# A graph network in one launch: edge lists without overlap, comparisons in halves, one more load slot, and closing work in pieces

### What is the reference?

```python
S = lambda h, w=1: segment_sum(w * h[src], dst, N)
deg  = segment_sum(ones, dst, N)           # 1 + deg with self loops
# L0: two SAGE layers
h = relu(S(x) / max(deg, 1) @ W1l.T + b1l + x @ W1r.T)
x = layernorm(x + S(h) / max(deg, 1) @ W2l.T + b2l + h @ W2r.T)
# L1: GCN to 64 and relu, then linear to 128;  L2: two GCN layers
x = layernorm(x + relu(gcn(x, W_conv, b_conv)) @ W_lin + b_lin)
x = layernorm(x + gcn(relu(gcn(x, W1, b1)), W2, b2))
# L3: three layers of three weighted hops
h = x
for l in range(3):
    out, z = h @ W[l, 0], h
    for k in (1, 2, 3):
        z = S(z, dinv[src] * edge_weight * dinv[dst])
        out = out + z @ W[l, k]
    h = relu(layernorm(h + out + bias[l]) * gamma[l] + beta[l])
return layernorm(x + h)
```

### Which lines change?

The lists of counts overlapped by 13 or 14 chunks of 128 edges at each border, and each kept only its own destinations; now each begins where the one before ends, and keeps what lies up to one column group beyond its own (`reach`). A list of n chunks is n scatters: 143, 353, 286 and 91 become 143, 340, 272 and 77. Of the first list, 53 scatters move from behind the branch to ahead of it, and `place(1)` from behind the flag to ahead of `summed(2)`. The first list waits for 12 cleared pieces of the matrix in place of 8. The degree walk's comparison of 21 x 128 elements for each tile becomes two. `raw` gets a fifth slot. The last stage's `post` of a group is cut into `post`, `last_layer` and `finished`, one step of the schedule apart.

```diff
+REACH = [min(c + 1, len(WHOLE.dense)) for c in CUTS[1:]]
-         for i, (chunk0, chunk1) in enumerate(((0, 143), (130, 483), (469, 755), (741, CHUNKS)))]
+         for i, (chunk0, chunk1) in enumerate(((0, 143), (143, 483), (483, 755), (755, CHUNKS)))]
-RAW = 4
+RAW = 5
+        raw.append(f_dst_flat.bitcast(BF16)[:, 0:UNIT * 512])
...
             pool.wait_ge(lanes_ready, 1)
-            wait_zeroed(pool, zeroed_counts, ZQ, 4 * CUTS[1])
+            wait_zeroed(pool, zeroed_counts, ZQ, 4 * REACH[0])
             for i in range(AHEAD_OF_ROWS):
                 scatter(0, i)
...
+            for i in range(AHEAD_OF_ROWS, LISTS[0].lane):
+                scatter(0, i)
 
             def fast():
-                for i in range(AHEAD_OF_ROWS, LISTS[0].lane):
-                    scatter(0, i)
                 for which in range(1, NC):
                     pool.wait_ge(lanes_ready, which + 1)
-                    wait_zeroed(pool, zeroed_counts, ZQ, 4 * CUTS[which + 1])
+                    wait_zeroed(pool, zeroed_counts, ZQ, 4 * REACH[which])
...
-                link(V.tensor_scalar(l_f0, l_dst, float(p.hi), None, ALU.is_lt))
+                link(V.tensor_scalar(l_f0, l_dst, float(p.reach), None, ALU.is_lt))
...
             dve.sem_inc(off_ready, 1)
+            place(1)
             for which in range(2, NC):
                 summed(which)
...
             dve.sem_inc(v_flag, 1)
-            for which in range(1, NC):
+            for which in range(2, NC):
                 place(which)
...
-                    of = f_dst[:, t, :].rearrange("p (s a) -> p s a", a=1).broadcast_to([P, SPAN, P])
-                    V.tensor_tensor(hot_tile[t % 2], nodes, of, ALU.is_equal).then_inc(hot_ready, 1)
+                    compared(t, 0, SPAN // 2)
+                    compared(t, SPAN // 2, SPAN).then_inc(hot_ready, 1)
...
                 for a in range(STAGES, STG):
                     p = SPLITS[a]
-                    for b in range(-SOON, p.turns[-1] + 2):
+                    for b in range(-SOON, p.turns[-1] + (4 if a == STG - 1 else 2)):
                         for batch in p.batches_at(b + SOON):
                             row_parts(a, batch)
+                        if a == STG - 1:
+                            for r in p.groups_at(p.turns, b - 3):
+                                finished(a, r)
+                            for r in p.groups_at(p.turns, b - 2):
+                                last_layer(a, r)
                         for r in p.groups_at(p.turns, b - 1):
                             post(a, r)
```

More of the change, by code:

```diff
@@ L124, with __init__ @@
 class Lanes:
-    def __init__(self, chunk0, chunk1, lo, hi):
-        self.edge0, self.lane, self.lo, self.hi = chunk0 * P, chunk1 - chunk0, lo, hi
+    def __init__(self, chunk0, chunk1, lo, hi, reach):
+        self.edge0, self.lane, self.lo, self.hi, self.reach = chunk0 * P, chunk1 - chunk0, lo, hi, reach
         self.width = NEAR + self.lane + NEAR + 1
         assert NEAR < self.lane and (not chunk0 or self.lane <= self.edge0)
-LISTS = [Lanes(chunk0, chunk1, 4 * CUTS[i] * P, min(4 * CUTS[i + 1] * P, N))
-         for i, (chunk0, chunk1) in enumerate(((0, 143), (130, 483), (469, 755), (741, CHUNKS)))]
-LISTS.append(Lanes(265, CHUNKS, LATE.ns * P, N))
+LISTS = [Lanes(chunk0, chunk1, 4 * CUTS[i] * P, min(4 * CUTS[i + 1] * P, N), min(WHOLE.starts[REACH[i]] * P, N))
+         for i, (chunk0, chunk1) in enumerate(((0, 143), (143, 483), (483, 755), (755, CHUNKS)))]
+LISTS.append(Lanes(265, CHUNKS, LATE.ns * P, N, N))
 LOADS = 6 * (NC - 1) + 10 + 2 * NC
@@ L735, in whole @@
             def whole(way):
-                pool.wait_ge(scattered[0], AHEAD_OF_ROWS * 16)
+                pool.wait_ge(scattered[0], LISTS[0].lane * 16)
                 pool.wait_ge(pad_out, 48)
@@ L825, in fast @@
                     p = SPLITS[a]
-                    for b in range(-SOON, p.turns[-1] + 2):
+                    for b in range(-SOON, p.turns[-1] + (4 if a == STG - 1 else 2)):
                         for batch in p.batches_at(b + SOON):
                             high_rows(a, batch)
+                        if a == STG - 1:
+                            for r in p.groups_at(p.turns, b - 3):
+                                finished_out(a, r)
+                            for r in p.groups_at(p.turns, b - 2):
+                                rooted_again(a, r)
                         if not turns_back(KINDS[a]):
@@ L837, in fast @@
                                 rooted(a, r)
-                                moved_out(a, r)
+                                if a < STG - 1:
+                                    moved_out(a, r)
                         if turns_back(KINDS[a]):
@@ L916, in norm_turned_out, with rooted_again, finished_out @@
                 act.activation(zT, t_bank[0][:, 0:SPLITS[a].order[r][3] * P], ACT.Copy).then_inc(norm_turned, 1)
+            def rooted_again(a, r):
+                w = SPLITS[a].order[r][3]
+                act.wait_ge(f_var, ln_turn(a, r) + 2)
+                act.activation(sd[:, 0:w], sd[:, 0:w], ACT.Sqrt).then_inc(f_sd, 1)
+            def finished_out(a, r):
+                first, w = SPLITS[a].order[r][2], SPLITS[a].order[r][3]
+                cols, x_to = slice(first, first + w), x_of(a + 1)
+                act.wait_ge(fin_rdy, r + 1)
+                if first + w == TILES:
+                    act.dma_start(out[(TILES - 1) * P:N, :], x_to[0:LAST, TILES - 1, :]).then_inc(f_out, 16)
+                    cols = slice(first, TILES - 1)
+                if cols.stop > first:
+                    act.dma_start(out_v[:, cols, :], x_to[:, cols, :]).then_inc(f_out, 16)
             def moved_out(a, r):
@@ L922, in moved_out @@
                 x_to = x_of(a + 1)
[L923 to L932, removed]
                 act.wait_ge(xo_rdy, xo_turn(a, r) + 1)
@@ L1572, in _ @@
             link(V.memset(flag[:, 0:1], 1.0))
-            for col, at, op in (*[(i, p.lo, ALU.is_lt) for i, p in enumerate(LISTS) if i],
+            for col, at, op in (*[(i, LISTS[i - 1].reach, ALU.is_lt) for i in range(1, NC)], (NC, LISTS[NC].lo, ALU.is_lt),
                                 *[(NC + 1 + i, p.hi, ALU.is_ge) for i, p in enumerate(LISTS[:NC - 1])]):
@@ L1625, in degree_walk, with compared @@
                 link(V.tensor_tensor(degree_of[:, :, 3], walk_rest, degree_of[:, :, 2], ALU.subtract))
-                nodes = iota[:, :].rearrange("p (a d) -> p a d", a=1).broadcast_to([P, SPAN, P])
+                def compared(t, lo, hi):
+                    nodes = iota[:, :].rearrange("p (a d) -> p a d", a=1).broadcast_to([P, hi - lo, P])
+                    of = f_dst[:, t, lo:hi].rearrange("p (s a) -> p s a", a=1).broadcast_to([P, hi - lo, P])
+                    return V.tensor_tensor(hot_tile[t % 2][:, lo:hi, :], nodes, of, ALU.is_equal)
                 for t in range(TILES):
@@ L1911, in post @@
                 turn = ln_turn(a, r)
-                spread_of(tt, w, turn)
+                spread_begun(tt, w)
+                if a == STG - 1:
+                    return
+                spread_done(w, turn)
                 if kind == "hop3":
@@ L1937, in post, with last_layer, finished @@
                     return
[L1938 to L1941, removed]
+                ins.then_inc(xo_rdy, 1)
+                dve.wait_ge(xo_rdy, xo_turn(a, r) + 1)
+            def last_layer(a, r):
+                first, w = SPLITS[a].order[r][2], SPLITS[a].order[r][3]
+                sl = slice(first, first + w)
+                xo, tt, x3 = xres[:, sl, :], t4[(GROUP0[a] + r) % 2][:, 0:w, :], x_of(a + 1)
+                gamma, beta = rows3[:, 1, LAYERS - 1, :], rows3[:, 2, LAYERS - 1, :]
+                spread_done(w, ln_turn(a, r))
+                for j in range(w):
+                    ins = V.scalar_tensor_tensor(tt[:, j, :], tt[:, j, :], mv[:, j, 0:1], gamma, ALU.subtract, ALU.mult)
                 then(ins)
+                for j in range(w):
+                    ins = V.scalar_tensor_tensor(tt[:, j, :], tt[:, j, :], rstd[:, j:j + 1], beta, ALU.mult, ALU.add)
+                then(ins)
+                then(V.tensor_scalar(xo, tt, 0.0, None, ALU.max))
                 dve.wait_ge(f_back, 16)
-                x3 = x_of(a + 1)
                 then(V.tensor_tensor(tt, xo, x3[:, sl, :], ALU.add))
-                spread_of(tt, w, turn + 1)
+                spread_begun(tt, w)
+            def finished(a, r):
+                first, w = SPLITS[a].order[r][2], SPLITS[a].order[r][3]
+                tt, x3 = t4[(GROUP0[a] + r) % 2][:, 0:w, :], x_of(a + 1)
+                spread_done(w, ln_turn(a, r) + 1)
                 for j in range(w):
@@ L1959, in narrow_out, with spread_begun @@
                 then(ins)
-            def spread_of(tt, w, turn):
+            def spread_begun(tt, w):
                 for j in range(w):
@@ L1968, in spread_of, with spread_done @@
                 V.tensor_scalar(sd[:, 0:w], mv[:, 0:w, 1], EPS, None, ALU.add).then_inc(f_var, 1)
```

(1 more changed line is left out.)

### What does the profiler show before the change?

One profiled execution on the slowest core, in us unless ns is written; L12 is line 12 of the kernel. 1 busy time (PEld: TensorE's weight loads), 2 busy tenths in 40 slices (PEclk: granted clock), 3 DMA queues, 4 the chain that ended last, 5 costly groups with the idle time before them and its releaser, 6 DMA issues.

```text
span 6507.7 us, 74887 instructions
## 1 busy us (share of the span) xinstructions
PE 5147.5 (79%) x25502; PEld 3183.1 (49%) x25503; DVE 3415.7 (52%) x9328; ACT 2135.6 (33%) x4031; POOL 4223.4 (65%) x4099
## 2 busy tenths in 40 slices
PE   0020064089977999999999999999999999999898
PEld 0010053078855887655545445554454545545444
DVE  8991631024455333355454665555546655455576
ACT  0000042056666676533232322322323223233222
POOL 4587777765666662176675775757757667577665
PEclk9999997589988999999999999999999999999999
DMA  9777053067777888888888898888889988899876
GB/s 362 288 305 309 28 171 106 0 208 253 233 275 249 266 259 278 282 312 300 310 322 305 310 318 295 313 296 318 319 299 326 304 297 314 296 324 306 317 286 226
DMA packets 633696, 1770.84 MB, mean 272 GB/s; under 512 B 127100, under 2 KB 377015, under 8 KB 529852
## 3 DMA queue, kind: packets, MB, share of 16 engines
q1 hardware_dynamic: 420622, 1473.28, 63.6%
q0 software_dynamic: 130064, 171.72, 8.6%
q10 hardware_dynamic: 82620, 120.98, 5.1%
HBM read 1530.55 MB, written 236.30 MB: 272 GB/s over the span
## 4 chain that ended last, share of the span: by engine, by line
PE 58%; POOL 16%; DVE 10%; issue 8%; DMA 5%; ACT 3%; ACTq 0%; SPq 0%; POOLq 0%; DVEq 0%
PE pwide L1240 38%; POOL counts L689 14%; PE pwide L1163 13%; PE pstep L1266 3%; DMA ring_f<-table,f_src 2%; POOL ring_f L731 2%; DMA raw<-counts 2%; PE pwide L1323 1%; ACT converted L849 1%; DVE room L1425 1%; DVE lane_val L1430 1%; DVE ring_f L1850 1%; DVE room L1431 1%; DVE stats L1963 1%; DVE zz L1875 1%
## 5 line engine op out<-in xcount | busy, mean ns | idle before, releaser
L731 POOL DMA_INDIRECT ring_f<-table,f_src x2592 | 2540.1, 980 | 1419.5 <-issue 635.3
L1240 PE MATMUL pwide<-room,acc 128*128 128x512 f32 (+2 forms) x4410 | 1885.7, 572 | 7.3 <-DMA room<-weights 7.3
L1163 PE MATMUL pwide<-converted,x_high 128*128 128x512 f32 (+2 forms) x3185 | 1156.4, 396 | 722.3 <-ACT converted L849 661.3
L1240 PE MATMUL pwide<-room,hcur 128*128 128x512 f32 (+2 forms) x3528 | 1499.5, 569 | 0.0
L858 ACT ACTIVATE ring_f<-ring_f,f_wgt 128x128 bf16<-128x128 f32 x2592 | 892.2, 393 | 1783.6 <-DMA ring_f<-table,f_src 1154.6
L1850 DVE SCALAR_TENSOR_TENSOR ring_f<-ring_f,f_wgt 128x128 f32<-128x128 f32 x2592 | 758.2, 347 | 1145.8 <-ACT ring_f L858 1144.5
L849 ACT ACTIVATE converted<-raw 128x2048 fp32r<-128x2048 bf16 (+2 forms) x583 | 961.5, 1671 | 1153.4 <-DMA raw<-counts 861.4
L689 POOL DMA_INDIRECT counts<-lane_val,lane_idx x873 | 992.3, 1137 | 401.3 <-issue 334.4
L1240 PEld LDWEIGHTS pwide<-room,acc 128*128 128x128 f32 x4410 | 806.8, 193 | 691.7 <-issue 630.4
L1163 PEld LDWEIGHTS pwide<-converted,x_high 128*128 128x128 f32 x3185 | 613.8, 196 | 844.9 <-issue 660.3
L1163 PE MATMUL pwide<-converted,x_low 128*128 128x512 f32 (+2 forms) x2548 | 959.2, 380 | 0.0
(11 more groups left out here) (321 smaller groups left out, 2721.0 us busy)
## 6 DMA issues: line engine op xcount, KB each, us to landing
room<-weights SPq DMA_DIRECT2D x693, 1024.0 KB
raw<-counts SPq DMA_DIRECT2D x605, 512.0 KB, 4.7
room<-weights SPq DMA_DIRECT2D x162, 768.0 KB
weights<-zz SPq DMA_DIRECT2D x63, 1792.0 KB
room<-weights SPq DMA_DIRECT2D x162, 512.0 KB
counts<-zz ACTq DMA_DIRECT2D x52, 1568.0 KB, 8.5
raw<-counts SPq DMA_DIRECT2D x110, 384.0 KB, 4.0
ring_f<-table,f_src POOLq DMA_INDIRECT x2592
```

Source lines behind the costliest of these rows:

```text
L731: pool.indirect_dma_start(out=ring_f[:, slot, :], out_offset=None, in_=rows_from[:, :], in_offset=bass.IndirectOffsetOnAxis(ap=f_src[:, c: ...
L1163: ins = pe.matmul(bank[:, 0:w * P], part[:, first + o, :], converted[n % CONVERTED][:, o * w * P:(o + 1) * w * P], start=u == 0 and o == 0 ...
L1240: ins = pe.matmul(bank[:, 0:w * P], x_of(a)[:, first + o, :], room[:, slot, o * w * P:(o + 1) * w * P], start=begins, stop=ends)
```

### What were the times without the change?

| what | before |
|---|---|
| median of 3 runs (lowest, highest) | 6525.66 us (6515.58, 6531.14) |
| profiled execution, its span | 6509.55 us, 6507.7 us |
| PE, DVE, ACT, POOL busy | 79%, 52%, 33%, 65% |
| chain that ended last: PE, POOL, DVE, issue | 58%, 16%, 10%, 8% |
| scatters of counts (L689): first, last start | 70.8 us, 1425.8 us |
| one of them: least, median, most | 954, 962, 2878 ns |
| scatters in the chain at 409.35 and 412.22 us | 2.57 and 2.56 us |
| group of a sweep of stage 1 in the chain | 26.3 us |

### What happened to the run time?

The kernel now needs 2.9% less time.

The changed kernel takes 6332.63 us (median; 6319.62 to 6354.52), the kernel before, measured with it, 6527.17 us: ratio 0.9708, 95% interval 0.9675 to 0.9742. That is 194.5 us less. The profiled execution took 6319.62 us, its span is 6317.7 us against 6507.7 us, 190.0 us less.

The account below looks back on a forecast made before the run. GpSimd's count-list scatters bound the kernel until about 1426 us; from 1464 us TensorE was nearly always busy. Lists 150, fifth slot 35 and closing work 5 us sum to 190 us: 6335 us, 8 in 10 between 6285 and 6405.

Parts of the forecast that it names:

- The forecast for the lists: Count lists' scatters on GpSimd: fewer and earlier scatters plus halved comparisons, less what comes back, save 150 us.
- The 53 scatters moved ahead of the branch: First count list: 53 scatters at 1.27 us leave the stretch behind the branch and fit into GpSimd's 55.4 us idle time.
- a later flag: Ahead of the branch: placing the second list now stands ahead of the flag, charged at 15 us.
- The 41 scatters that go: Count lists: 41 of 873 scatters disappear, at 1.27 us apiece.
- the other side: Whole kernel: later lists, scatters still held for two comparisons and a fifth load slowing the others give 6545 us; slower 0.02.
- the longer wait for cleared columns: Count lists: on the slower side, this wait and the flag delay every list; no size of its own.
- Comparisons in halves: Degree comparisons, 325 to 488 us: halves let nearly two scatters through, taken as 50 scatters, 64 us.
- as if held once per comparison: Degree comparisons, 325 to 488 us: each scatter in the chain lasts about 2.57 us, held once per VectorE comparison.
- 18 us given back: Last count list, 14 scatters shorter: four column groups before it keep TensorE for most of its length; some 18 us return.
- The fifth slot: Stage with a single half of x: a fifth raw slot eases conversion's waits for raw blocks, 35 us expected.
- four slots allow a unit per 1.6 us, five one per 1.3 us: Raw loads and conversion: a block lands 4.7 us after issue, conversion takes 1.67 us, so slots set these rates.
- The last stage in pieces: Last stage: its closing work done in pieces gives 5 us.

### Why was the prediction right?

The prediction said 6335 us (6285 to 6405), and faster with a chance of 0.96; measured were 6332.63 us. The main cause is that GpSimd's scatters of the count lists end earlier: the last one starts at 1271.4 us instead of 1425.8 us, and these 154.4 us make up most of the 190.0 us between the two profiled spans. The forecast for the lists was 150 us. In both kernels GpSimd is the bound of this part to its last scatter: the chain of waits (start us, us, what) goes from it into the load, the conversion and TensorE. Before:

```profile
1425.84 2.12 DMA counts<-lane_val,lane_idx
1427.97 3.51 DMA raw<-counts
1431.50 1.49 ACT converted L849
1433.13 7.05 PE pwide L1163 x24
```

After:

```profile
1271.40 2.13 DMA counts<-lane_val,lane_idx
1273.55 3.38 DMA raw<-counts
1276.95 1.49 ACT converted L857
1278.58 6.37 PE pwide L1176 x24
```

Term by term. The effects on the lists were measured by putting one part of the change back at a time; each is how much later the last scatter then started, against 1279.6 us in a kernel with the lists as changed. Traces with the same lists lie up to 8 us apart.

- The 53 scatters moved ahead of the branch that VectorE's flag decides. The forecast counted them at 53 x 1.27 = 67 us, less 15 us for a later flag: 52 us. It also said that they fit into GpSimd's idle time of 55.4 us ahead of the branch, and by its own 67 us they do not; no more than the idle time can be won. In the changed kernel they fill the 68 us from 238.85 to 307.20 us. With them put back GpSimd idled 43.8 us ahead of the branch, and its last scatter came 42.2 us later. The later flag was not felt, because the 53 scatters outlast the wait for it. With the overlapping lists put back, where they ended earlier, GpSimd idled 2.67 us behind them and went on at 304.79 us, where with the old order it had gone on at 283.39 us: so the flag does seem to come later, but behind these scatters.
- The 41 scatters that go, forecast 41 x 1.27 = 52 us. With the overlapping lists alone put back, the last scatter came 79 us later. One scatter was held up there for 39.86 us, which cost 33 us by an estimate; about 46 us are left. They are net of a cost that the prediction named only on the other side, the longer wait for cleared columns: in the changed kernel the first scatter starts 10.4 us later than before.
- Comparisons in halves, forecast 64 us. With whole comparisons put back, the last scatter came 58.8 us later. The reading "as if held once per comparison" was right: scatters start 2.87 us apart beside whole comparisons of 2.89 us, 1.47 us apart beside halves of 1.48 us. Beside the comparisons 96 scatters pass in place of 50, so 46 more, where 50 were forecast. VectorE compares two operands that both lie in SBUF, the on-chip memory, and GpSimd's scatter takes its indices and values from SBUF. The Trainium skill's page "SBUF — State Buffer" says in "Who interferes with whom" that a VectorE instruction with two SBUF inputs contends with a GpSimd instruction that reads SBUF; these 2.87 and 1.47 us agree.
- 18 us given back because TensorE, at work on four column groups, would outlast part of the shorter last list. This was mis-sized: in the window from 1260 to 1270 us TensorE was busy 9.98 of 10 us, but the last scatter came at 1271.4 us, and GpSimd still ended last. So nothing was given back, though only just.
- The fifth slot, forecast 35 us in the one stage with a single half of x; measured 29.8 us from the last scatter to the hops, 24.7 of them in that stage, which went from 302.3 to 277.6 us. With four slots put back it took 307.6 us, and the stretch to the hops 1300.4 us against 1263.4 us. The place was right, but the step "four slots allow a unit per 1.6 us, five one per 1.3 us" failed: the 169 units took 1.79 and 1.64 us each. By that step the stage would have gained some 50 us; the prediction took 35 without a working. The waits show what was left: ScalarE's wait for loads fell from 101 to 41 us, but its wait for TensorE to free a converted unit rose from 14 to 53 us, and VectorE, which converts every second unit there, still waited 74.5 us for loads (92.9 before). TensorE waited for VectorE's conversions as long as before (37.9 against 36.9 us). So the loads still bind in part, through VectorE's units; whether a faster second converter or a fifth converted unit would free them was not tried.
- The last stage in pieces, forecast 5 us: 11.2 us in the last stretch. TensorE's wait for VectorE there, which splits the gathered rows for it, fell from 37.6 to 26.6 us; with the closing work in one piece again it was 39.2 us.

So the mechanism was right, and the closeness of the sum is in part luck. On the lists the first three of these came to 42, 46 and 59 us where 52, 52 and 64 were forecast, 21 us too much, and this was offset by the 18 us that were not given back: 147 against 150 us (between 1425.8 and 1279.6 us lie 146.2). Behind the lists, 5 us too much on the slot and 6 us too little on the last stage offset each other. The hops between took 5.4 us more than before, and why stays open.

Times say the same more coarsely. By the ratios to the kernel before, whole comparisons cost 0.0059 or 38 us, where the traces show 59, and the old order costs 0.0036 or 23 us, where they show 42. The changed kernel's own four times lie 35 us apart and its trace is of the fastest, so its median stands some way above its trace.

### What carries over to other kernels?

Where GpSimd issues small indirect DMAs beside long VectorE instructions with two SBUF operands, look whether one gets through per instruction, as here at 2.87 and 1.47 us. Then cutting the instruction in two lets a second one through; here it cost VectorE 3.4 us in 140.7. An idle time of the bounding engine ahead of a branch can be filled with work that both branches do; what is won is the idle time, not the length of the work that is moved. Before counting one more buffer at its full rate, see which engines free the buffers: here it relieved one of two converters, and the stage gained 24.7 us where the rate alone would have given some 50.

### What did the runs show of the hardware?

With the overlapping lists put back, one scatter was held for 39.86 us, through 27 half comparisons without a pause, and was let go only as they ended. It had started after a break of 5.74 us in GpSimd's issue. In the trace of the changed kernel a break of 4.69 us ahead of the same scatter, the 257th, was followed by scatters at the usual 1.47 us:

```profile
477.43 1.19 POOL L691 DMA_INDIRECT counts<-lane_val,lane_idx  x1 [4.69 <-issue]
478.92 1.10 POOL L691 DMA_INDIRECT counts<-lane_val,lane_idx  x1 [0.30 <-issue]
```

So halves let a scatter through each time as long as GpSimd keeps in step, but a scatter out of step can be shut out until VectorE pauses; this was seen once.

It may be what spreads the times. With the overlapping lists they fall into two pairs some 35 us apart, close to the 33 us that the held scatter is estimated to cost, and the granted clock does not part the pairs (0.926 and 0.968 in the long ones, 0.931 and 0.972 in the short). In the three kernels whose traces have the break amid half comparisons, the four times of each spread over 35, 39 and 22 us. With the 53 scatters put back behind the branch the comparisons were halved too, but the break of 4.07 us came at 522.8 us, after they had ended at 508.1 us, and the times lie within 9.4 us; with whole comparisons it also came after them, and the times lie within 12 us. The kernel before has its break behind the comparisons as well, and seven of its times lie within 23 us, so the spread alone proves little. Only one execution with a held scatter left a trace, and a pause between comparisons was not tried.
